# Attention of an early-fusion block: four loops of 40 steps become one run of 160 steps

## The diff under test

The loop over batches is unrolled into one run of 160 steps. Keys and values have two buffers, and those of the next batch are computed during the steps of this one. For that a single bank, Q, becomes an auxiliary bank that has a fixed order of uses (`AUX`): queries, half a key pair, half a value tile, the turned row, the logits, the ranks. Each use waits in TensorE's stream until the use before it has been taken out (`aux_taken`). The halves of the queries are exchanged by two DMA transfers, issued by GpSimd, where VectorE and ScalarE copied them. A row tile's normalisations and routing come one to three rows later than its steps. The waits hold constants where they held registers. The copies of the scores stay with ScalarE, and the copies of the turned tiles still alternate between ScalarE and VectorE. The core of the diff, new lines in the order ScalarE, GpSimd, VectorE, TensorE after the tables:

```diff
+    PER_BATCH = NT * H
+    STEPS = B * PER_BATCH
+    NSLOTS = 3
+    aux = [("q", 0), ("v", 0, 2 * NX)]
+    V_STEPS = [(0, 5)] + [(j, h) for j in range(1, NX) for h in (1, 5)] + [(NX, 1), (NX, 3), (NX, 5)]
+    AUX_AT = {}
+    for m in range(STEPS):
+        row, h = divmod(m, H)
+        b, j = divmod(row, NT)
+        now = []
+        if m == 0:
+            now.append(("v", 0, 2 * NX + 1))
+        if h == 0 and row + 1 < TILES:
+            now.append(("q", row + 1))
+        if h == 2 and row >= 2:
+            now.append(("turn", row - 2))
+        if h == 4 and row >= 2:
+            now.append(("route", row - 2))
+        if h == 7 and row >= 2:
+            now.append(("rank", row - 2))
+        if b + 1 < B and j < NX and h in (3, 6):
+            now.append(("k", b + 1, j, h // 6))
+        if b + 1 < B and (j, h) in V_STEPS:
+            now.append(("v", b + 1, V_STEPS.index((j, h))))
+        AUX_AT[m] = now
+        aux += now
+    aux += [("b1",)]
+    for T in (TILES - 2, TILES - 1):
+        aux += [("turn", T), ("route", T), ("rank", T)]
+    AUX = {use: n for n, use in enumerate(aux)}
...
+        KHL = [part[:, :].rearrange("p (h n) -> p h n", h=H) for part in (kh_even, kh_odd)]
+        Vt = [part.rearrange("p (t n) -> p t n", t=NT)
+              for part in (stage[:, 0:NT * H * D], V[:, :])]
...
+            def queries_hi(r):
+                act.wait_ge(aux_filled, AUX["q", r] + 1)
+                if r >= 2:
+                    act.wait_ge(scored, (r - 1) * H)
+                    act.wait_ge(q_crossed, 32 * (r - 1))
...
+            for m in range(STEPS + LAG):
+                for use in AUX_AT.get(m, ()):
+                    if use[0] == "q":
+                        queries_hi(use[1])
+                    if use[0] == "k":
+                        keys_hi(*use[1:])
+                    if use[0] == "v":
+                        values(*use[1:])
+                    if use[0] == "turn":
+                        keep_turned(use[1])
+                row, h = divmod(m, H)
+                if m < STEPS:
+                    copy_scores(m)
+                if m >= LAG and m % 2 == LAG % 2:
+                    evacuate(m - LAG)
+                if m < STEPS and h == 5 and row >= 2:
+                    sum_logits(row - 2)
+                if 1 <= m <= STEPS:
+                    exponentials(m - 1)
...
+            def cross_queries(r):
+                pool.wait_ge(q_lo, r + 1)
+                pool.wait_ge(aux_taken, AUX["q", r] + 1)
+                if r >= 2:
+                    pool.wait_ge(scored, (r - 1) * H)
+                pool.dma_start(QX[0:K, r % 2, :, :], QS[K:2 * K, r % 2, :, :]).then_inc(q_crossed, 16)
+                pool.dma_start(QX[K:2 * K, r % 2, :, :], QS[0:K, r % 2, :, :]).then_inc(q_crossed, 16)
+            cross_queries(0)
+            for m in range(STEPS):
+                row, h = divmod(m, H)
+                if h == 0 and row >= 2:
+                    power(1, row - 2)
+                if h == 5 and row >= 1:
+                    power(0, row - 1)
+                pool.wait_ge(rden_done, m + 1)
+                if m >= 2:
+                    pool.wait_ge(p_turned, m - 1)
+                settle_pool()
+                nc.gpsimd.tensor_scalar(pn[:, m % 2, 0:S], prob[:, m % 2, :], rden[:, m % 2:m % 2 + 1], 1.0,
+                                        ALU.mult, ALU.mult).then_inc(p_normed, 1)
+                if h == 1 and row + 1 < TILES:
+                    cross_queries(row + 1)
+                if h == 2 and row >= 3:
+                    find_rows(row - 3)
+                if h == 3 and row >= 2:
+                    stage_rows(row - 2)
+                if h == 4 and row >= 3:
+                    scatter_rows(row - 3)
+                if h == 6 and row >= 2:
+                    keep_best(row - 2)
...
+            for m in range(STEPS):
+                row, h = divmod(m, H)
+                if h == 4 and row >= 1:
+                    attention_residual(row - 1)
+                mark_zeros(m)
+                if row >= 2:
+                    if h == 0:
+                        mean_and_variance(row - 2, 1)
+                    if h == 5:
+                        mark_largest(row - 2)
+                    if h == 6:
+                        choose_expert(row - 2)
+                if row >= 3 and h == 0:
+                    places_by_expert(row - 3)
+                if row >= 1:
+                    if h == 5:
+                        mean_and_variance(row - 1, 0)
+                    if h == 7:
+                        add_residual(row - 1)
+                mask_and_max(m)
+                if m >= 2:
+                    reciprocals(m - 2)
+                if m == 0:
+                    first_values(3, 2)
+                for use in AUX_AT[m]:
+                    if use[0] == "q":
+                        queries_lo(use[1])
+                    if use[0] == "k":
+                        keys_lo(*use[1:])
+                if row >= 3 and h == 0:
+                    find_places(row - 3)
+                if row >= 2:
+                    if h == 1:
+                        third_normalisation(row - 2)
+                    if h == 4:
+                        negate_logits(row - 2)
+                    if h == 5:
+                        highest_order(row - 2)
+                    if h == 7:
+                        evacuate_ranks(row - 2)
+                if row >= 1:
+                    if h == 4:
+                        sums(row - 1, 0)
+                    if h == 6:
+                        scale(row - 1)
+                    if h == 7:
+                        sums(row - 1, 1)
+                if m > LAG and m % 2 != LAG % 2:
+                    evacuate(m - LAG)
...
+            def aux_bank(*use):
+                if AUX[use] > 0:
+                    pe.wait_ge(aux_taken, AUX[use])
+                return Q
+            def turn_tile(T):
+                pe.wait_ge(x3_done, T + 1)
+                to = aux_bank("turn", T)
+                nc.tensor.transpose(to[:, 0:P], x3[:, :], ident[:, :]).then_inc(aux_filled, 1)
...
+            def keys(b, i, part):
+                to = aux_bank("k", b, i, part)
+                a, c = ((0, FIRST), (FIRST, SP))[part]
+                nc.tensor.matmul(to[:, 0:c - a], WkS[:, i * P:(i + 1) * P], xT_all[:, b, a:c],
+                                 start=True, stop=True).then_inc(aux_filled, 1)
+            def queries(r):
+                to = aux_bank("q", r)
+                b, t = divmod(r, NT)
+                for i in range(H // 2):
+                    last = nc.tensor.matmul(to[:, i * P:(i + 1) * P], WqS[:, i * P:(i + 1) * P],
+                                            xT_all[:, b, t * P:(t + 1) * P], start=True, stop=True)
+                last.then_inc(aux_filled, 1)
...
+            def scores(g):
+                r, h = divmod(g, H)
+                b, t = divmod(r, NT)
+                if g >= 2:
+                    pe.wait_ge(copied, g - 1)
+                if h == 0:
+                    pe.wait_ge(q_crossed, 32 * (r + 1))
+                if t == 0 and h == 0 and b >= 1:
+                    pe.wait_ge(aux_taken, AUX["k", b, H // 2 - 1, 1] + 1)
+                to = slots[g % 2]
+                for a, c in ((0, FIRST), (FIRST, SP)):
+                    for part, query in enumerate((QS, QX)):
+                        last = nc.tensor.matmul(to[:, AT + a:AT + c], query[:, r % 2, h, :],
+                                                KHL[b % 2][:, h, a:c],
+                                                start=(part == 0), stop=(part == 1))
+                last.then_inc(scored, 1)
...
+            for m in range(STEPS + LAG + 1):
+                now = AUX_AT.get(m, ())
+                for use in now:
+                    if m > 0 and use[0] == "q":
+                        queries(use[1])
+                    if use[0] == "k":
+                        keys(*use[1:])
+                if m < STEPS:
+                    if m == 0:
+                        pe.wait_ge(first_k_lo, 8)
+                    if m == 1:
+                        pe.wait_ge(first_values_act, 2)
+                    scores(m)
+                if m == 0:
+                    pe.wait_ge(first_values_act, 1)
+                    first_values(2, 1)
+                for use in now:
+                    if use[0] == "v":
+                        new_values(*use[1:])
+                if m == 0:
+                    pe.wait_ge(first_values_vec, 1)
+                    first_values(3, 2)
+                    queries(1)
+                for use in now:
+                    if use[0] == "turn":
+                        turn_tile(use[1])
+                if m == LAG:
+                    pe.wait_ge(first_values_vec, 2)
+                if LAG <= m < STEPS + LAG:
+                    turn(m - LAG)
+                for use in now:
+                    if use[0] == "route":
+                        route_tile(use[1])
```

(224 more changed lines are left out.)

568 lines of the change are left out of this document (187 added, 381 removed).

## The computation

```python
q = (x @ Wq).reshape(b, s, H, K); k = (x @ Wk).reshape(b, s, H, K); v = (x @ Wv).reshape(b, s, H, D)   # H = 8, K = 64, D = 128
scores = jnp.einsum('bqhk,bshk->hbqs', q, k) / np.sqrt(K)
scores = jnp.where(scores == 0, -1e9, scores)
att = jax.nn.softmax(scores, axis=-1)
o = jnp.einsum('hbqs,bshd->bqhd', att, v).reshape(b, s, H * D) @ Wo + bo
h = x_in + layernorm(o + x) * gamma + beta
# then: logits = layernorm(h) @ Ws + bs, the best expert of each token, and that expert's two-layer network
```

## Baseline

| | before |
|---|---|
| median of 3 runs | 690.31 us (689.94 to 692.1) |
| span of the profiled execution | 691.0 us |
| TensorE (PE) busy | 570.1 us, 83% |
| VectorE (DVE) busy | 499.1 us, 72% |
| ScalarE (ACT) busy | 425.8 us, 62% |
| GpSimd (POOL) busy | 285.4 us, 41% |

### One profiled run, no edit

One profiled execution on the slowest core, in us unless ns is written; L12 is line 12 of the kernel. 1 busy time (PEld: TensorE's weight loads), 2 busy tenths in 40 slices (PEclk: granted clock), 3 DMA queues, 4 the chain that ended last, 5 costly groups with the idle time before them and its releaser, 6 DMA issues.

```text
span 691.0 us, 14939 instructions
## 1 busy us (share of the span) xinstructions
PE 570.1 (83%) x4067; PEld 513.6 (74%) x4068; DVE 499.1 (72%) x1473; ACT 425.8 (62%) x876; POOL 285.4 (41%) x433
## 2 busy tenths in 40 slices
PE   3994988988878998988798998878898997548894
PEld 2982588988855888988478888864898897447783
DVE  0518788889747898876678898847888897455662
ACT  3113688777547788864587788537877786224551
POOL 3103044565411654565025654540455654523333
PEclk9557999999999999999999999999999999768998
DMA  9639990000000000000000000000000000021000
GB/s 254 142 106 291 274 201 1 2 5 5 2 8 1 5 1 3 7 4 7 2 1 6 4 1 6 5 8 1 2 5 4 5 2 5 8 75 45 20 24 9
DMA packets 35189, 26.96 MB, mean 39 GB/s; under 512 B 2389, under 2 KB 31807, under 8 KB 34972
## 3 DMA queue, kind: packets, MB, share of 16 engines
q1 hardware_dynamic: 30620, 21.58, 12.8%
q0 software_dynamic: 1792, 3.02, 1.4%
q10 hardware_dynamic: 2688, 1.32, 0.9%
HBM read 12.90 MB, written 13.74 MB: 39 GB/s over the span
## 4 chain that ended last, share of the span: by engine, by line
issue 31%; PE 24%; DVE 17%; POOL 14%; ACT 4%; DMA 3%; DVEq 2%; SPq 2%; POOLq 1%; ACTq 0%
POOL pn L603 7%; PE O L1160 7%; PE PT L1150 4%; PE SL L1133 3%; DVE zero_mark L849 3%; DMA h_row<-in_txt_dram 2%; POOL stat L555 2%; PE SL L1179 2%; PE SL L1225 2%; DVE score L856 2%; PE O L1235 2%; PE SL L1169 2%; PE Q L1120 2%; POOL spread L552 1%; DVE QS L822 1%
## 5 line engine op out<-in xcount | busy, mean ns | idle before, releaser
L603 POOL TENSOR_SCALAR pn<-prob,rden 128x577 f32<-128x577 f32 x160 | 129.2, 808 | 261.2 <-DVE rden L840 235.8
L1160 PE MATMUL O<-V,pT 128*128 128x128 f32 (+1 forms) x1600 | 210.4, 279 | 7.4 <-DVE y_row L723 7.4
L1160 PEld LDWEIGHTS O<-V,pT 128*128 128x128 f32 (+1 forms) x1600 | 195.4, 195 | 11.6 <-issue 10.8
L856 DVE CUSTOM_DVE_ANT_0 score<-score,zero_mark 128x577 f32<-128x577 f32 x160 | 134.3, 839 | 12.3 <-DVE zero_mark L849 9.3
L419 ACT ACTIVATE prob<-score,rmax 128x577 f32<-128x577 f32 x160 | 123.9, 774 | 20.3 <-DVE rmax L856 19.2
L1150 PE MATMUL PT<-ident,pn 128*128 128x128 f32 (+1 forms) x800 | 118.7, 280 | 17.6 <-POOL pn L603 17.6
L412 ACT ACTIVATE score<-SL 128x577 f32<-128x577 f32 x160 | 104.5, 653 | 19.1 <-PE SL L1133 5.9
L1150 PEld LDWEIGHTS PT<-ident,pn 128*128 128x128 f32 (+1 forms) x800 | 92.9, 144 | 23.3 <-POOL pn L603 22.8
L1133 PE MATMUL SL<-KHL,QS 128*128 128x290 f32 x320 | 105.3, 343 | 4.4 <-ACT score L412 1.7
L426 ACT ACTIVATE pT<-PT 128x640 f32<-128x640 f32 x80 | 56.2, 703 | 67.4 <-PE PT L1150 65.9
L849 DVE TENSOR_SCALAR zero_mark<-score 128x577 f32<-128x577 f32 x160 | 91.5, 572 | 6.2 <-ACT score L412 4.7
(11 more groups left out here) (169 smaller groups left out, 817.7 us busy)
## 6 DMA issues: line engine op xcount, KB each, us to landing
rows_by_expert<-blank SPq DMA_DIRECT2D x8, 1254.0 KB, 13.9
stage<-in_x_dram SPq DMA_DIRECT2D x12, 196.0 KB
stage<-in_L_ffn_W_dram SPq DMA_DIRECT2D x1, 2048.0 KB, 8.8
stage<-in_L_tok_W_dram SPq DMA_DIRECT2D x1, 1176.0 KB, 5.8
V<-rows_by_expert SPq DMA_DIRECT2D x17, 66.0 KB, 1.8
h_row<-in_txt_dram ACTq DMA_DIRECT2D x4, 256.0 KB, 13.8
V<-in_L_attn_Wv_dram SPq DMA_DIRECT2D x1, 512.0 KB, 7.1
V<-in_L_attn_Wo_dram SPq DMA_DIRECT2D x1, 512.0 KB, 12.8
```

The lines of the kernel that those rows point to most:

```text
L603: nc.gpsimd.tensor_scalar(pn[:, g % 2, 0:S], prob[:, g % 2, :], rden[:, g % 2:g % 2 + 1], 1.0, ALU.mult, ALU.mult).then_inc(p_normed, 1)
L856: nc.vector.tensor_tensor_reduce(score[:, g % 2, :], score[:, g % 2, :], zero_mark[:, :], -(K ** -0.5), 3e38, ALU.add, ALU.min, rmax[:, g ...
L1160: last = nc.tensor.matmul(O[:, 0:D], pT[0:n, g % 2, t * P:(t + 1) * P], Vt[0:n, t, h * D:(h + 1) * D], start=(h == 0 and t == 0), stop=(h ...
```

## Timing with the edit

Change in run time: +30.6%.

The changed kernel takes 902.89 us (median of 4 runs, 892.92 to 904.25) where the kernel before, timed beside it, takes 690.12 us: a ratio of 1.3055, 95% interval [1.297, 1.314]. In the profiled execution the span grew from 691.0 to 900.0 us, and nearly all of that lies between the first and the last zero mark.

What follows compares the result with a forecast made beforehand. VectorE's stream was taken as close to the limit inside a row, with TensorE near it. Removing seams saves at most 75 us, but added waits make twenty rows 530 us instead of 509, some 20 us more: 711 us, range 650 to 755.

Steps and rivals of the forecast that it cites:

- The seams: Three gaps between batches, about 25 us each; the change removes them, gaining at most 75 us.
- The mechanism: Added waits in VectorE's stream, from auxiliary-bank uses ahead of score copies and late GpSimd powers; 7 to 10 us a full row.
- After the ranks: Queries follow VectorE's emptying of the auxiliary bank: about 3 us until it has scores, of which it can fill one.
- values after queries: Auxiliary-bank use that can be filled only once VectorE has emptied the one before; about 1.5 us.
- values after logits: Auxiliary-bank use that can be filled only once VectorE has emptied the one before; about 1.7 us.
- the turned row: Auxiliary-bank use after the row's normalisation, waiting in the same way on VectorE; about 0.6 us.
- the sum of a row: Waits of some 7 to 10 us a full row against 2.4 us of gaps before, so 26 to 29 us for most rows.
- The roots: GpSimd raises to the power behind a scaling, in the step needing the result: about 1.8 us, twice a row.
- The average: Twenty rows at about 26.5 us: 530 us for the steps in place of 509 us.
- the queries' 0.89 us: TensorE's time for queries after the ranks, one link in the roughly 3 us until VectorE has scores.
- ScalarE and TensorE run far enough ahead to hide the waits: Rival: most waits hidden, 23.5 us a row, steps 470 us, kernel ends at 651 us; faster given 0.32.
- the work of keys and values inside the steps is the cost: Rival from the experiments: this work and the lower clock cost wherever they stand; about 900 us for single edits; no chance given.

## Afterwards

### Why the prediction was right in kind and much too small

**The main cause.** The kernel became 213 us slower because its rows turned into a chain of round trips that begin and end in VectorE's stream. VectorE stood 194.1 us for score copies that came late, most of them behind uses of a shared bank that VectorE itself had first to empty, and 126.7 us in three direct waits (two inverse roots and the attention output) for results whose inputs it had given only shortly before. In the kernel before, the same waits came to 22.5 us. With the shared bank's uses put behind the scores and the three direct waits shortened, and everything else of the change kept, the kernel took 703.13 us in place of 902.89, so these two undo 200 of the 213 us. The uses alone, put behind, gave 99 us back, and the late scores ahead of the three steps that queries and value halves hold up fell from 114.0 to 4.8 us; the direct waits alone gave 127 us back. The forecast had been 711 us, with a range of 650 to 755 us.

**The seams went as forecast.** The prediction gave 75 us for them. After the change no step starts with the former gap (a row across a seam had taken 44.7 us in place of 21.7), and that gain is in the measured time. So the rows themselves lost more than 213 us: 20 rows of 21.7 us had taken 434 us, and the steps now took 705.3 us, 271 us more. Of these the two edits together gave 192 us back (705.3 - 513.2 us), and 79 us stayed.

**The mechanism was named.** The prediction said that ScalarE takes the auxiliary bank ahead of the scores, that the uses depend on VectorE, and that GpSimd's roots come in the very step that needs them. All three were seen. After the ranks it gave VectorE a wait of about 2 us (3 us, one of them filled); the trace has this one at 2.97 us:

```profile
325.30 0.17 DVE L831 COPY ranks<-Q 128x16 f32<-128x16 f32 x1
...
325.53 1.88 PE L1190 MATMUL Q<-xT_all,WqS 128*128 128x128 f32 x8 [2.57 <-DVE ranks L831]
...
327.45 1.21 ACT L424 ACTIVATE QS<-Q 64x512 fp32r<-64x512 f32 x2 [5.01 <-PE Q L1190]
...
329.37 0.46 DVE L899 TENSOR_SCALAR zero_mark<-score 128x577 f32<-128x577 f32 x1 [2.97 <-ACT score L457]
```

The other uses that it priced in this way came out near it as well. Queries, values after queries, values after logits and the turned row were put at 2 + 1.5 + 1.7 + 0.6 = 5.8 us a row; the late scores of the steps 0, 1, 5 and 2, where they lie, summed to 123.0 us, 6.2 us a row.

**The step that failed was the sum of a row.** "Some 7 to 10 us a full row" of waits, so 26 to 29 us, were forecast. The late scores and the direct waits came to 320.8 us, 16.0 us a row, and the average row to 705.3 / 20 = 35.3 us against the forecast 26.5. Two waits stood at nothing in the sum, and they are 5.6 us of the 6.6 us a row that its terms lacked.

- The wait for the attention output was missed. It is taken for the row before ahead of the zero marks of step 4, but TensorE finishes its last head only in that same step, after VectorE has copied a turned tile out at the end of step 3. It cost 46.3 us, 2.3 us a row, and taking it later, with nothing else changed, gave 34 us back.
- The late scores of step 3 were missed: 66.2 us, 3.3 us a row, the largest of the late scores. In step 2 TensorE has to turn an older head and multiply it by the values before it comes to the scores of step 3, and it can turn only when VectorE has copied the turned tile before that one out, at the end of step 1 and behind the second root. With the key half of step 3 in between, the scores came to VectorE 6.1 us after the end of its copy, and it had stood 4.03 us:

```profile
299.35 0.82 DVE L892 COPY pT<-PT 128x640 f32<-128x640 f32 x1
...
300.32 1.30 PE L1231 MATMUL PT<-ident,pn 128*128 128x128 f32 x5 [0.47 <-DVE pT L892]
...
301.41 2.34 PE L1244 MATMUL O<-V,pT 128*128 128x128 f32 x10
...
303.55 1.17 PE L1183 MATMUL Q<-xT_all,WkS 128*128 128x290 f32 x2
...
306.30 0.47 DVE L899 TENSOR_SCALAR zero_mark<-score 128x577 f32<-128x577 f32 x1 [4.03 <-ACT score L457]
```

  In the last batch, without a key half, these scores were late too, by 2.3 to 3.2 us a row. With the shared bank's uses behind the scores they came to 41.1 us, with the direct waits shortened to 42.6 us, with both to 22.9 us. No run moved the turn and the values by themselves, so their share is read from the chain and not tested.
- The roots were priced at 1.8 us each. The second cost 32.5 / 19 = 1.7 us. The first cost 47.9 / 19 = 2.5 us: in GpSimd's stream the scatter of a row, 1.11 us in the trace, stands between the scaling and the power. Computing both roots one scaling earlier, with nothing else changed, gave 91 us back.
- The average was set below the prediction's own terms. Late scores and roots as it priced them are 5.8 + 2 x 1.8 = 9.4 us, and with the 19.3 us of VectorE's work 28.7 us a row; the 26.5 us that it went on with leave 7.2 us for waits.

**The clock** made some of the links longer. The prediction took the queries' 0.89 us from the kernel before, whose timeline shows them at 1.06 us; in the lines above they took 1.88 us. The windows before, while and after they ran (columns: stretch, length, busy us of TensorE, its weight loads, VectorE, ScalarE and GpSimd, granted clock, DMA):

```profile
322.00:325.50 3.50, 0.96 (x9) 0.77 (x7) 1.99 (x8) 0.44 (x2) 1.36 (x3) 1.00 0.07 22
325.50:328.60 3.10, 3.07 (x15) 3.06 (x15) 0.90 (x2) 1.12 (x2) 0.75 (x1) 0.54 0.00 0
...
329.20:331.00 1.80, 1.80 (x16) 1.60 (x14) 1.51 (x7) 1.60 (x4) 0.00 (x0) 1.00 0.00 0
```

TensorE was busy 0.96 of 3.5 us; in the next 3.1 us the granted clock was 0.54, close to the lower level (1.2 of 2.4 GHz, 0.5), and after TensorE had been busy there it was 1.00 again. The Trainium skill ("TensorE: Matmul & The Clock Gate", Part 1: The HAM clock gate) says that the throttled clock is the default and activity releases it; the rows agree. The wait alone does not make the queries long: with the shared bank's uses behind the scores, they took 1.16 us at a granted clock of 1.00 after TensorE had stood 1.47 us:

```profile
350.43 1.16 PE L1190 MATMUL Q<-xT_all,WqS 128*128 128x128 f32 x8 [1.47 <-DVE ranks L831]
```

```profile
350.40:351.60 1.20, 1.17 (x10) 1.15 (x11) 1.20 (x4) 0.00 (x0) 0.75 (x1) 1.00 0.00 0
```

Over the steps the granted clock was 0.98 before, 0.88 in the changed kernel and 0.98 with both edits, and TensorE's busy time there 446.5, 511.3 and 438.9 us. So the lower clock came with the waits and went with them, though the keys and values stayed inside the steps. How much of the 213 us it added on top of the waits was not separated by any run.

**The rivals.** That ScalarE and TensorE run far enough ahead to hide the waits, which would have made the kernel faster, did not come true: VectorE's busy share over the steps fell from 80% to 52%. That the work of keys and values inside the steps is the cost is ruled out as the main one: with the same work and other places in the streams the kernel takes 703 us.

**What stays open.** With both repairs the kernel is still 2.1% slower than before: a row takes 26.7 us in the first three batches and 24.2 us in the last, against 21.7 us. VectorE still stands 74.3 us for scores there, most of it ahead of the steps 3, 2 and 6 (22.9, 18.0 and 12.0 us), and 24.7 us for the high part of the queries. Which uses of the shared bank, and which of TensorE's work ahead of the scores, make that up was not tried.

### What to carry to other kernels

When work of the next block is threaded into a loop that is bound by one in-order engine, write down for each new wait from which instruction of that engine its input comes, and how many instructions of its stream stand between the two: with fewer than the round trip takes, the rest is lost in each turn, and such losses add up (91 and 34 us apart, 127 us together). A shared bank with a fixed order of uses ties every use to the emptying of the one before, so its uses belong behind the copies that the bound engine needs in the same step: the same instructions in that place took 99 us less. Follow each round trip through everything that stands ahead of the wanted result in the streams on its way, older work included: the largest late wait, 66.2 us ahead of step 3, went through a turn and a product of an older head that the forecast had left out. Price its links by whole durations, not by the piece of one that lay on a chain, and allow for a lower clock: the queries took 1.06 us in the kernel before, and 1.88 us at a granted clock of 0.54.

### What the runs showed of the hardware

Loading of instructions by DMA did not grow when the loop was unrolled to 160 steps. The instruction queues moved 38 + 51 packets before and 31 + 36 after:

```profile
q8 instruction: 38, 0.62, 0.4%
q14 instruction: 51, 0.42, 0.2%
```

```profile
q8 instruction: 31, 0.51, 0.2%
q14 instruction: 36, 0.29, 0.1%
```

The exchange of the query halves by DMA, 40 transfers with a median of 3.6 us from issue to landing, is wanted by TensorE seven steps later. TensorE never stood for it in the changed kernel, and 0.9 us, once, with both edits.

The same zero mark of 128x577 took VectorE 572 ns on average and up to 1554 ns in the kernel before, and 466 ns and at most 574 ns in the changed one; what stretched it before was not tried.
